# Splitting the weights of a linear-attention layer in its short turns: other engines, other order, waits per tile

### Which function is being tuned?

```python
x = x + _L1_attn_ref(_layernorm(x), qkv_w, out_w, gate_w, norm_w)   # the third of four layers

def _L1_attn_ref(hidden_states, qkv_w, out_w, gate_w, norm_w):
    BATCH, SEQ, HIDDEN = (2, 512, 512)      # here x is (2, 1024, 512)
    HEADS, HEAD_DIM, BLOCK = (32, 128, 32)
    ...
    qkv = jax.nn.silu(hidden_states @ qkv_w.T)
    qkv = qkv.reshape(b, s, h, 3, d)
    ...
    def step(kv, blk):
        cq, ck, cv = blk
        scores = jnp.einsum('bhnd,bhmd->bhnm', cq, ck) * diag_decay
        intra = jnp.einsum('bhnm,bhmd->bhnd', scores, cv)
        inter = jnp.einsum('bhnd,bhde->bhne', cq * q_decay, kv)
        kv_next = kv * block_decay + jnp.einsum('bhnd,bhne->bhde', ck * k_decay, cv)
        return (kv_next, intra + inter)
    ...
    xf = attn.astype(jnp.float32)
    xf = xf * jax.lax.rsqrt(jnp.mean(xf * xf, axis=-1, keepdims=True) + EPS)
    normed = norm_w * xf.astype(attn.dtype)
    gate = jax.nn.sigmoid(hidden_states @ gate_w.T)
    return gate * normed @ out_w.T
```

### What was edited?

- On VectorE `sum_weights`, which makes the sums of quarters, stands ahead of `keep_state` in short turns.
- In short turns the four `qg` tiles of the next turn were cast and subtracted by VectorE. Now ScalarE casts all four high halves, VectorE subtracts two low halves (ahead of gate and low_y), and GpSimd subtracts the other two, behind its eight `kv` ones and ahead of `add_squares` and `add_corner`. ScalarE's casts are spread otherwise over its program.
- In turn 0 the order of the splits is quarters, `qg`, sums; in the others it stays quarters, sums, `qg`.
- TensorE waits for the `qg` tiles one by one, inside the first columns of QUERY, for the quarters at KEY and for the sums at a pair; before, it waited for the last tile of a kind.
- After a turn of one pair the quarters are loaded ahead of the output weights of that turn.

```diff
--- before.py
+++ after.py
@@ -1000,29 +1000,34 @@
     if g < 0:
         return ([("qg", 0, j) for j in range(KC)] + [("out", 0, j) for j in range(HP)]
                 + [("kv", 0, j) for j in range(QUARTERS + SUMS)])
-    kv = [("kv", g + 1, j) for j in range(QUARTERS + SUMS if g + 1 < TURNS else KC + 1)]
-    qg = [("qg", g + 1, j) for j in range(KC if g + 1 < TURNS and g not in SHORT else 0)]
-    return kv + qg + [("out", g, j) for j in range(HP if g else 0)]
-
-
-ALL_SPLITS = [one for g in range(-1, TURNS) for one in splits_of(g)]
+    quarters = [("kv", g + 1, j) for j in range(QUARTERS if g + 1 < TURNS else KC + 1)]
+    sums = [("kv", g + 1, QUARTERS + j) for j in range(SUMS if g + 1 < TURNS else 0)]
+    qg = [("qg", g + 1, j) for j in range(KC if g + 1 < TURNS else 0)]
+    out = [("out", g, j) for j in range(HP if g else 0)]
+    return quarters + (sums + qg if g else qg + sums) + out
+
+
+def on_vector(g):
+
+    return [("qg", g + 1, j) for j in range(HALF_KC if g in SHORT else 0)]
+
+
+def on_gpsimd(g):
+    return [one for one in splits_of(g) if one not in on_vector(g)]
+
+
 SPLIT_EARLY = KC + HP
-SPLIT_POSITIONS = {one: n for n, one in enumerate(ALL_SPLITS)}
-
-
-def split_position(one):
-    return SPLIT_POSITIONS[one]
-
-
-VECTOR_SPLITS = [("qg", g + 1, j) for g in SHORT for j in range(KC)]
-
-
-def wait_split(pe, buf, one):
-
-    if one in VECTOR_SPLITS:
-        pe.wait_ge(buf.vector_lo, VECTOR_SPLITS.index(one) + 1)
+HIGH_POSITIONS = {one: n for n, one in enumerate(one for g in range(-1, TURNS) for one in splits_of(g))}
+LOW_POSITIONS = {one: n for n, one in enumerate(one for g in range(-1, TURNS) for one in on_gpsimd(g))}
+VECTOR_POSITIONS = {one: n for n, one in enumerate(one for g in range(TURNS) for one in on_vector(g))}
+
+
+def wait_split(engine, buf, one):
+
+    if one in VECTOR_POSITIONS:
+        engine.wait_ge(buf.vector_lo, VECTOR_POSITIONS[one] + 1)
     else:
-        pe.wait_ge(buf.split_lo, split_position(one) + 1)
+        engine.wait_ge(buf.split_lo, LOW_POSITIONS[one] + 1)
 
 
 class DecayBuffers:
@@ -1054,7 +1059,6 @@
         self.sums_made = high.sem("l1_sums_made")
         self.split_hi = high.sem("l1_split_hi")
         self.split_lo = high.sem("l1_split_lo")
-        self.vector_hi = high.sem("l1_vector_hi")
         self.vector_lo = high.sem("l1_vector_lo")
         self.decays_in = high.sems("l1_decays_in", 2)
         self.fixed_in = high.sem("l1_fixed_in")
@@ -1096,21 +1100,17 @@
 def split_low(nc, pool, buf, one):
 
     kind, turn, j = one
-    pool.wait_ge(buf.split_hi, split_position(one) + 1)
+    pool.wait_ge(buf.split_hi, HIGH_POSITIONS[one] + 1)
     if kind == "kv" and turn < TURNS:
         pool.wait_ge(buf.sums_made, SUMS * (turn + 1))
     raw, hi, lo = buf.parts(one)
     nc.gpsimd.tensor_tensor(lo, raw, hi, ALU.subtract).then_inc(buf.split_lo, 1)
 
 
-def split_on_vector(dve, buf, one):
-
-    _, turn, j = one
-    n = VECTOR_SPLITS.index(one) + 1
+def split_low_on_vector(dve, buf, one):
+
+    dve.wait_ge(buf.split_hi, HIGH_POSITIONS[one] + 1)
     raw, hi, lo = buf.parts(one)
-    dve.wait_ge(buf.qg_in[j // 2], 32 * (turn + 1))
-    dve.tensor_copy(hi, raw).then_inc(buf.vector_hi, 1)
-    dve.wait_ge(buf.vector_hi, n)
     dve.tensor_tensor(lo, raw, hi, ALU.subtract).then_inc(buf.vector_lo, 1)
 
 
@@ -1518,12 +1518,16 @@
         def load(one, src, sem):
             sp.dma_start(buf.raw(one), src).then_inc(sem, 16)
 
+        def load_keys_values(g):
+            sp.wait_ge(produced, ends(g - 2) if g > 1 else 1)
+            for j in range(QUARTERS if g < TURNS else KC + 1):
+                one = ("kv", g, j)
+                n = buf.raw(one).shape[1]
+                load(one, w1[g, KC + j] if g < TURNS else ffn_w[:, DIM * j:DIM * j + n], buf.kv_in)
+
         for g in range(TURNS):
-            sp.wait_ge(produced, ends(g - 1) if g else 1)
-            for j in range(QUARTERS if g < LAST else KC + 1):
-                one = ("kv", g + 1, j)
-                n = buf.raw(one).shape[1]
-                load(one, w1[g + 1, KC + j] if g < LAST else ffn_w[:, DIM * j:DIM * j + n], buf.kv_in)
+            if g == 0 or len(PAIRS_OF[g - 1]) > 1:
+                load_keys_values(g + 1)
             if 1 <= g < LAST:
 
                 sp.wait_ge(masked, 2 * HP * g)
@@ -1534,6 +1538,8 @@
                 sp.wait_ge(produced, product(g, GATE))
                 for j in range(KC):
                     load(("qg", g + 1, j), w1[g + 1, j], buf.qg_in[j // 2])
+            if len(PAIRS_OF[g]) == 1:
+                load_keys_values(g + 2)
             if g:
                 sp.wait_ge(projected, OWN * g)
                 for j in range(HP):
@@ -1571,7 +1577,7 @@
                                     ).then_inc(corner, 1)
 
         for g in range(TURNS):
-            splits = iter(splits_of(g))
+            splits = iter(on_gpsimd(g))
 
             def split(count):
                 for one in itertools.islice(splits, count):
@@ -1588,9 +1594,9 @@
                 split(3)
             elif g in SHORT:
                 decay_queries(g)
-                split(6)
+                split(QUARTERS + SUMS)
+                split(KC - HALF_KC)
                 add_squares(g - 1)
-                split(2)
                 for i, both in PAIRS_OF[g]:
                     if both:
                         add_corner(g, i)
@@ -1733,14 +1739,15 @@
                 take_pair(2, 1, 0)
             elif g in SHORT:
                 take(g, QUERY)
+                split(QUARTERS)
                 take(g, GATE)
-                split(2)
+                split(SUMS)
                 take(g, KEY)
-                split(2)
+                split(HALF_KC)
                 square(g - 1)
+                split(KC - HALF_KC)
                 take(g, VALUE)
                 high_y(g - 1)
-                split(2)
                 for i, both in PAIRS_OF[g]:
                     if both:
                         take_pair(i, 1, 1)
@@ -1866,18 +1873,19 @@
                 sum_weights(dve, dve, buf, 1)
         for g in range(TURNS):
             if g < LAST:
-                if g:
+                if g in SHORT:
+                    scale_keys(g - 1, last_pair(g - 1))
+                    sum_weights(dve, dve, buf, g + 1)
+                    keep_state(g - 1)
+                    for one in on_vector(g):
+                        split_low_on_vector(dve, buf, one)
+                elif g:
                     scale_keys(g - 1, last_pair(g - 1))
                     keep_state(g - 1)
                     sum_weights(dve, dve, buf, g + 1)
-                on_vector = [("qg", g + 1, j) for j in range(KC) if g in SHORT]
-                for one in on_vector[0:KC // 2]:
-                    split_on_vector(dve, buf, one)
                 if g:
                     gate(g - 1)
                     low_y(g - 1)
-                for one in on_vector[KC // 2:]:
-                    split_on_vector(dve, buf, one)
                 for i, both in PAIRS_OF[g]:
                     if i:
                         scale_keys(g, i - 1)
@@ -1933,10 +1941,20 @@
                 pe.wait_ge(FREE_SEM[name], count)
             return ps_ring[BANK[key]]
 
+        HI, LO = 1, 2
+
+        def weight_ready(one, part):
+            if part == HI:
+                pe.wait_ge(buf.split_hi, HIGH_POSITIONS[one] + 1)
+            else:
+                wait_split(pe, buf, one)
+
         def needs(turn, what):
 
-            kind, j = {QUERY: ("qg", KC - 1), GATE: ("qg", KC - 1)}.get(what, ("kv", QUARTERS + SUMS - 1))
-            wait_split(pe, buf, (kind, turn, j))
+            if what in (KEY, VALUE):
+                weight_ready(("kv", turn, QUARTERS - 1), LO)
+            else:
+                weight_ready(("kv", turn, QUARTERS + SUMS - 1), LO)
 
         def own_weight(g, what, part, c, at, width):
             one = ("qg", g, c)
@@ -1947,12 +1965,15 @@
 
         def columns_product(g, what, at):
 
-            needs(g, what)
+            if what == KEY:
+                needs(g, what)
             bank = free((g, what))
             for h in range(HP):
                 k = 0
-                for weight, x in passes((1, 2), buf.own):
+                for weight, x in passes((HI, LO), buf.own):
                     for c in range(KC):
+                        if what == QUERY and h == 0 and (weight == LO or k < KC):
+                            weight_ready(("qg", g, c), weight)
                         mm = pe.matmul(bank[:, WIDTH * h:WIDTH * (h + 1)], own_weight(g, what, weight, c, at + P * h, P),
                                        x[:, c, :], start=(k == 0), stop=(k == 3 * KC - 1))
                         k += 1
@@ -2067,7 +2088,7 @@
 
         def project(g):
             pe.wait_ge(y_lo_done, g + 1)
-            pe.wait_ge(buf.split_lo, split_position(("out", g, HP - 1)) + 1)
+            weight_ready(("out", g, HP - 1), LO)
             for t in range(OWN):
                 n = 0
```

(2 more changed lines are left out.)

### Where does the old version spend its time?

One profiled execution on the slowest core, in us unless ns is written; L12 is line 12 of the kernel. 1 busy time (PEld: TensorE's weight loads), 2 busy tenths in 40 slices (PEclk: granted clock), 3 DMA queues, 4 the chain that ended last, 5 costly groups with the idle time before them and its releaser, 6 DMA issues.

```text
span 968.5 us, 17311 instructions; the slowest of 8 cores (963.4 to 968.5 us)
## 1 busy us (share of the span) xinstructions
PE 920.5 (95%) x6800; PEld 741.6 (77%) x6800; DVE 569.9 (59%) x942; ACT 510.4 (53%) x888; POOL 452.1 (47%) x405
## 2 busy tenths in 40 slices
PE   3999999999999999989998999989989999999998
PEld 2887433444443387889998999989989999999996
DVE  4569877787775057756466573574563454454534
ACT  4430676776777743844554445445534545545432
POOL 5420241112122553475756855566475575576530
PEclk9999999999999999999999999999999999999999
DMA  6136222033410000222433133313303413312110
GB/s 212 39 113 136 88 43 53 17 62 85 87 28 2 1 12 1 88 66 73 124 109 131 26 113 125 102 52 110 131 23 112 129 40 113 109 57 98 50 28 23
DMA packets 41383, 72.88 MB, mean 75 GB/s; under 512 B 5686, under 2 KB 10998, under 8 KB 41303
## 3 DMA queue, kind: packets, MB, share of 16 engines
q1 hardware_dynamic: 41303, 71.78, 25.6%
HBM read 67.11 MB, written 4.46 MB: 74 GB/s over the span
## 4 chain that ended last, share of the span: by engine, by line
PE 49%; DVE 7%; POOL 3%; ACT 2%; issue 2%; DMA 1%; DVEq 0%; SPq 0%; ACTq 0%; POOLq 0%
PE bank L1979 16%; PE bank L1956 14%; PE bank L1969 4%; PE bank L2075 3%; PE bank L2035 3%; PE bank L1368 2%; POOL l_qg_lo L1103 1%; DVE l_qg_hi L1112 1%; PE bank L2065 1%; PE bank L2062 1%; PE bank L2051 1%; POOL l_prior_keys_values L1570 1%; DVE l_qg_lo L1114 1%; PE bank L2277 1%; DVE l_y_lo L1860 1%
## 5 line engine op out<-in xcount | busy, mean ns | idle before, releaser
L826 DVE TENSOR_REDUCE att_max<-bank 128x1 f32<-128x640 f32 (+7 forms) x176 | 173.7, 1026 | 45.1 <-PE bank L867 43.4
L785 ACT ACTIVATE att_exp<-bank 128x512 f32<-128x512 f32 x288 | 162.0, 599 | 58.3 <-PE bank L888 54.5
L761 POOL TENSOR_SCALAR_AFFINE_SELECT att_exp<-att_exp 128x512 f32<-128x512 f32 x64 | 39.5, 634 | 199.7 <-ACT att_exp L785 199.6
L1979 PE MATMUL bank<-l_kv_first_hi,l_rows 128*128 128x256 f32 x672 | 108.7, 284 | 0.0
L888 PE MATMUL bank<-att_QT,att_KT 99*128 99x512 bf16 (+3 forms) x384 | 101.9, 329 | 4.2 <-ACT att_exp L785 1.1
L1826 DVE TENSOR_TENSOR l_prior_keys_values<-l_prior_keys_values,l_k_scales 128x256 f32<-128x256 f32 x82 | 75.0, 954 | 46.4 <-ACT l_prior_keys_values L1675 44.5
L864 PE MATMUL bank<-att_KT,att_QT 96*128 96x512 bf16 (+3 forms) x384 | 95.9, 327 | 2.4 <-DVE att_max L826 1.7
L1979 PEld LDWEIGHTS bank<-l_kv_first_hi,l_rows 128*128 128x128 f32 x672 | 91.9, 188 | 1.7
L1979 PE MATMUL bank<-l_kv_second_hi,l_rows 128*128 128x256 f32 x480 | 78.0, 284 | 8.4 <-ACT l_kept_products L1652 5.7
L888 PEld LDWEIGHTS bank<-att_QT,att_KT 99*128 99x128 bf16 x384 | 31.0, 98 | 63.9 <-ACT att_exp L785 44.3
L1956 PE MATMUL bank<-l_own,l_qg_hi 128*128 128x256 f32 x512 | 74.9, 282 | 3.4 <-POOL l_qg_lo L1103 2.7
(11 more groups left out here) (276 smaller groups left out, 2068.9 us busy)
## 6 DMA issues: line engine op xcount, KB each, us to landing
l_qg_raw<-in_L_weights SPq DMA_DIRECT2D x64, 256.0 KB, 3.8
l_kv_first_raw<-in_L_weights SPq DMA_DIRECT2D x32, 256.0 KB, 4.6
l_decays<-in_decays SPq DMA_DIRECT2D x16, 512.0 KB, 6.2
l_out_raw<-in_L_weights SPq DMA_DIRECT2D x32, 256.0 KB, 2.9
l_kv_second_raw<-in_L_weights SPq DMA_DIRECT2D x32, 256.0 KB, 4.3
query_parts<-att_exp SPq DMA_DIRECT2D x24, 128.0 KB, 2.3
att_QT<-query_parts SPq DMA_DIRECT2D x7, 384.0 KB, 6.2
att_exp<-in_L_attn_qkv SPq DMA_DIRECT2D x7, 256.0 KB, 7.4
```

Of the source, the lines that this page charges most:

```text
L761: nc.gpsimd.affine_select(e, e, [[0, REP], [1, P]], ALU.is_ge, zero, base=0, channel_multiplier=-1).then_inc(causal, 1)
L785: nc.scalar.activation(E[:, U % RING, j, :], score_bank(i), ACT.Exp, scale=SCALE).then_inc(e_ready, 1)
L826: dve.tensor_reduce(mx[:, g % 2, heads[0]:heads[-1] + 1, q], columns(slot, q, len(heads), step), AX_X, ALU.max).then_inc(s_read, 1)
L1979: mm = pe.matmul(to, x[:, i, rows, P * c:P * (c + 1)], weight[:, HALF * c:HALF * (c + 1)], start=(start and k == 0), stop=(stop and k == 3 ...
```

### How long did it take before?

| | |
|---|---|
| median time of 2 runs | 977.17 us (970.6 and 983.74) |
| the profiled execution, its own time | 970.05 us |
| its span, slowest core | 968.5 us (cores from 963.4) |
| PE busy | 920.5 us (95%) |
| PEld busy | 741.6 us (77%) |
| DVE busy | 569.9 us (59%) |
| ACT busy | 510.4 us (53%) |
| POOL busy | 452.1 us (47%) |
| granted clock by core | 0.998 to 1.0 |

### Did it help?

Slower: a run takes 2.1% more time than it did.

The changed kernel takes 997.27 us (median of 11 runs, 986.92 to 1040.73), the kernel before 971.29 us (10 runs, 968.46 to 983.74). The lowest times are 986.92 and 968.46 us. The medians stand as 1.027 to 1. That ratio is 1.0212, with a 95% interval of 1.0156 to 1.0268: slower, by about 2%; whether it is more or less than 2% stays undecided.

The account below looks back on a forecast made before the run. It took TensorE as nearly always busy in the linear layer, so only its 12.8 us of idle waits counted. Gains of 2 + 3 + 0, about 5 us off 970.05, gave 966 us with a rounded allowance, between 960 and 976.

Parts of the forecast that it names:

- The step that failed: Turns 5, 7 and 9: VectorE combines about 5 us earlier, but the chain ends at GpSimd's corner; gain nothing, give or take 0.7 us each.
- allowance for work released sooner: Whole kernel: a rounded allowance for ScalarE's earlier casts releasing work sooner, attached to the 966 us forecast.
- Turn 3: Turn 3: the 2.5 us wait for the copy ends as VectorE gates earlier, plus 1 us of clock; net 3 us.
- The start of turn 1: Turn 1's start: the 2.7 us wait for low halves goes; later queries may be held up about 1 us; net about 2 us.
- The corner: GpSimd, turns 5, 7 and 9: about 2.5 us returned, two added subtractions cost 2.6 us, so the corner comes at the same time.
- the strongest way to a slower kernel: GpSimd delays the corner 2.6 us in turns 5, 7, 9 and holds up queries: about 12 us against 5 regained, 977 us.
- The sum: Whole kernel: 2 + 3 + 0, about 5 us off the profiled 970.05 us, given as 966 us.
- The clock: Turn 3's stretch: granted clock of 0.94 over 28.1 us, worth at most 1.7 us; 1 us counted as gain.

### Why was the prediction wrong?

**The main cause.** The forecast was 5 us faster; the kernel became about 2% slower (lowest times 986.92 against 968.46 us). In the short turns, those that multiply fewer pairs, ScalarE's program draws its casts of weights in a fixed order. The change places all twelve casts of key, value and query weights ahead of the pairs, so the two casts left for the slots inside the taking of the first pair are those of the output weights. Their load starts only after TensorE's projection of the turn before, and ScalarE waits up to 11.8 us for it, with the steps that free TensorE's banks and finish the keys queued behind. TensorE then stands idle 2.9 to 5.0 us in each of five turns (17.1 us on the slowest core) and works at a reduced clock behind. Two runs show this from both sides. With only these casts moved behind the pairs in the changed kernel, core 2 went from 983.6 to 970.2 us (968.4 to 972.2 in four executions). With these casts put into the first pair in the kernel before, by an edit of one number, it went from 966.3 to 983.9 us (983.9 to 987.8 in four executions).

**The step that failed.** The prediction said that in turns 5, 7 and 9 VectorE's combination of the pair's products comes about 5 us earlier and the chain then ends at the corner, the last part of a pair that GpSimd adds. The first half held: VectorE's combination began 1.5 us behind ScalarE's copy instead of 7.0. But the chain ended at ScalarE's casts of output weights. The prediction used ScalarE's order for the steps of a pair and took its casts only as an allowance for work released sooner; it put their waits at nothing. Writing out which cast fills each slot, with the time of that cast's load beside it, would have shown the wait: before the change the slots of the first pair held casts of the sums, whose data was there, and the output casts came later.

**Turn 3.** The prediction counted 3 us here: the 2.5 us wait for the copy ends, because VectorE has less to do and gates earlier, and 1 us of clock comes back. It had read both from one core. In the kernel before, the wait for the copy in turn 3 was 2.5 us on core 7, 1.0 to 1.2 us on three others and absent on four, and in the same stretch the clock of all cores but core 7 was 1.00; core 0, with 1.0 us of this wait and none of the clock's loss, ended at 967.9 us against 968.5, so the kernel could not have gained 3 us by it. And gating did not come earlier. With both misplaced groups of casts put right (output casts behind all pairs, casts of quarters behind GATE's taking instead of ahead of it), core 2 had 1.0 us of wait before pair 0 and 1.3 us in it in turn 3, where it had none before. VectorE had fewer operations, but the two that stood ahead of gate, for which `high_y` and the copy have to wait, started only when ScalarE had cast their high halves, and beside GpSimd they took 3.6 us (in turn 5). Before, four operations stood there and took 2.2 us, since GpSimd was not subtracting yet. Fewer operations on an engine did not mean an earlier result.

**The start of turn 1.** It forecast that the 2.7 us wait for query low halves goes and about 1 us comes back a turn later. The first half held. In the run with both groups of casts moved, 1.22 + 0.83 = 2.05 us came back at the queries of turn 2, where the net gain was 0.65 us instead of 2.

**The corner.** It forecast that GpSimd's corner comes at the same time: the end of a 1.0 us wait and of a slowdown return 2.5 us, two added subtractions cost 2.6. The numbers it gave make only 1.0 + (5.55 - 4 x 1.29) = 1.4 us. The wait did go, but the slowdown stayed: the eight subtractions that were there already took 11.4 us in turn 7 against 11.7 before, so GpSimd's stretch up to the corner grew from 14.8 to 15.8 us. Once the output casts were out of the way, this decided turns 5, 7 and 9. From GpSimd's scaling of the queries to TensorE's start behind the corner it was 17.5 us before and 18.5 to 18.6 us with both groups moved. A slower GpSimd, at 2.6 us in such a turn, was also part of what the prediction named as the strongest way to a slower kernel; it was real, at 1.0 us, but not what made the kernel 2% slower.

**The sum.** 970.05 less 5 is 965 us; the prediction's rounding to 966 with an allowance for work released sooner goes the wrong way, by 1 us, and changes nothing in the outcome.

**The clock.** It counted 1 us back in turn 3. Instead the longer waits cost clock: on core 2 it went from 0.998 to 0.992, a shortfall of 0.008 x 984 = 7.9 us against 0.002 x 966 = 1.9 us, part of which falls into the idle time itself. When the waits behind the output casts were removed it was back at 0.997 without anything else being done.

**What the rest of the change is worth.** Without the misplaced casts it still costs about 4 us (970.2 against 966.3 us on core 2), and TensorE's waits in the linear layer add up to 15.1 us against 10.3. The largest part is the later corner in turns 5, 7 and 9, about 3 x 1.05 = 3.2 us. In turns 7 and 9 it stayed the same when the waits ahead of it were removed: with gate ahead of VectorE's subtractions TensorE had no wait ahead of the corner and 3.7 to 3.9 us behind it, and started 18.6 us behind the scaling of the queries all the same. The new waits of 2.3 us in turn 3, where TensorE does not wait behind a corner, come from VectorE's subtractions ahead of gate; the net gain at turns 1 and 2 is 0.65 us. Together that is 3.2 + 2.3 - 0.6 = 4.9 us, against 4.8 us more of waits. Whether the sums ahead of the state's copy cost anything was not tried alone.

### What carries over to other kernels?

When slots in an engine's program are filled from a running list, write out what each slot holds after the change, and for each item when its data arrives; an item that waits for a load blocks all behind it on that engine. Put casts of late loads behind whatever frees a bank for TensorE. Here a wait of 3 to 5 us on TensorE cost itself and up to about 2 us of clock behind it, while waits of 1.0, 1.3 and 1.2 us in one turn cost no clock. Before removing a wait, look for the next point at which the engine waits: if that point is fixed by another engine's chain, the time comes back there, and as one long wait it can cost clock as well. Read a wait on every core before counting on it.

### What did the runs show of the hardware that was not expected?

One VectorE subtraction of two SBUF inputs, 128x512 in float32, took 0.69 us with GpSimd idle. With GpSimd subtracting back to back it took mostly 1.2 to 1.9 us. In the run with gate ahead of VectorE's subtractions one took 7.97 us in turn 5 on core 2: GpSimd ran through its row of subtractions at an undisturbed 1.24 to 1.28 us each, and VectorE's operation ended 0.6 us after that row. In seven of the eight cores of that run the longest was between 7.96 and 8.09 us. The Trainium skill ("SBUF — State Buffer", SBUF: two separate sides) states that the port pair VectorE and GpSimd share is a lock held for the whole instruction, and that the other one "fully blocks". The traces agree with blocking, and show besides that VectorE can be passed over for several GpSimd instructions in a row. What decides between 1.8 and 8 us was not found.
